# The next sequence's expert rows added up inside the expert phase of the one before, and Q stacks copied ahead of K stacks

## The edit

DVE's adding up and first norm (`combine`, `ahead_norm`) leave the head of the loop. For sequence 1 they stand ahead of the loop; for the others DVE does one or two tiles of them behind the quantisation of each tile from the third on in the last stage of the sequence before. ACT writes ZN ahead of the last norm of that stage. The sums now lie in `Xin` (upper half of V), ZN in Kh. The norm in the middle and the last one have their own buffers and semaphores. The loop runs three times and the fourth sequence is written out behind it. Within a sequence: all Q copies of a pair are issued ahead of its K copies, ACT writes X (the second norm) ahead of the V copies, PE computes the first V tile ahead of the first scores, POOL copies the scores' vector `svb`, and the ACT table for the norm is loaded one tile earlier.

```diff
-        R = OT[:, 0:2, :]...
+        R, ZN = Xin, Y2
-        ZN = OTf[:, 2 * S:4 * S]...
...
 # SyncE
-                    if p % 4 == 0:
-                        F["qkv"].wait(sp, b, p + 4)
+                    if p == NB:
+                        F["qkv"].wait(sp, b, 8)
...
+                    for dst, high, parts in ((Qs, Qh, (0, 1, 0)), (Ks, Kh, (0, 0, 1))):
+                        low = Ql if dst is Qs else Kl
+                        if p == 0:
+                            F["qkv"].wait(sp, b, 2 if dst is Qs else 4)
...
 # ACT
+            def ahead_norm(b, ahead):
+                F["ve"].wait(act, b, 1, ahead)
+                F["rs"].inc(act.activation(lnv[:, :, :], ve[:, :, :], ACT.Ln))
+                F["rs"].wait(act, b, 1, ahead)
+                F["rs"].inc(act.activation(y0[:, :, :], lnv[:, :, :], ACT.Exp, scale=-0.5))
+                F["nm"].wait(act, b, 1, ahead)
+                hold(act, "act")
+                for t in range(TT):
+                    F["zn"].inc(act.activation(ZN[:, t, :], R[:, t, :], ACT.Identity, scale=rstd[:, 1, t:t + 1], bias=nmr[:, 1, t:t + 1]))
...
-                ln_root(0, 2)
-                for t in range(TT):
-                    F["zn"].inc(scaled(ZN, R, 1, t))
                 turned(0, scale=True)
...
+                if more:
+                    ahead_norm(b, 1)
+                late_norm(1)
+
+            ahead_norm(0, 0)
+            with act.Fori(0, B - 1) as b:
+                sequence(b, True)
+            sequence(B - 1, False)
...
 # PE
+                values(0)
+                maxima(3)
                 F["qkv"].wait(pe, b, 8)
-                for t in range(TT):
-                    maxima(4 * (t + 1))
+                for t in range(1, TT):
+                    maxima(6 * t - 2)
                     values(t)
...
 # DVE
+            def combine(b, ahead, link, rows):
+                F["svc"].wait(dve, b, 1, ahead)
+                F["xin"].wait(dve, b, 16, ahead)
+                for t in rows:
+                    F[f"gat{t // 2}"].wait(dve, b, 64, ahead)
+                    hold(dve, "dve")
+                    F["y1"].inc(dve.scalar_tensor_tensor(R[:, t, :], Y1[:, t, :], svb[:, 0, t:t + 1], Xin[:, t, :], ALU.mult, ALU.add))
+                for t in rows:
+                    F["y1"].wait(dve, b, t + 1, ahead)
+                    F["y2"].inc(dve.scalar_tensor_tensor(R[:, t, :], Y2[:, t, :], svb[:, 1, t:t + 1], R[:, t, :], ALU.mult, ALU.add))
+                F["y2"].wait(dve, b, rows[-1] + 1, ahead)
+                hold(dve, "dve")
+                row_statistics(R, rows, link)
...
+                    if more and t >= 2:
+                        combine(b, 1, step, ((0, 1), (2,), (3,), (4,), (5,), (6, 7))[t - 2])
+                if more:
+                    ahead_norm(b, 1, step)
                 ffn_add(TT - 2)
                 ffn_add(TT - 1)
                 F["dr"].wait(dve, b, TT)
-                layer_norm(2, R2, None)
+                layer_norm(1, R2)
...
+            for rows in ((0, 1), (2,), (3,), (4,), (5,), (6, 7)):
+                combine(0, 0, step, rows)
+            ahead_norm(0, 0, step)
+            with dve.Fori(0, B - 1) as b:
+                sequence(b, True)
+            sequence(B - 1, False)
```

More of the change, by code:

```diff
@@ L60, in inc, with wait @@
         self.seen += times * by
-    def wait(self, eng, b, n):
-        eng.wait_ge(self.sem, b * self.per + n)
+    def wait(self, eng, b, n, ahead=0):
+        eng.wait_ge(self.sem, b * self.per + (ahead * self.per + n))
 class Count:
@@ L123, in transformer @@
         nmr = sb("nmr", [P, 2, TT])
+        vl = sb("vl", [P, TT])
+        ll = sb("ll", [P, TT])
+        yl = sb("yl", [P, TT])
+        tl = sb("tl", [P, TT])
+        rl = sb("rl", [P, TT])
+        nl = sb("nl", [P, TT])
         below = sb("below", [P, P])
@@ L171, in transformer @@
         rc = sb("rc", [P, 2, HEADS])
-        R = OT[:, 0:2, :].rearrange("p g s -> p (g s)").rearrange("p (t d) -> p t d", t=TT)
         Vf = V[:, :, :, :].rearrange("p k h c -> p (k h c)")
@@ L211, in transformer @@
         Kl = [OT[:, 2, :], Kl1[:, :]]
-        ZN = OTf[:, 2 * S:4 * S].rearrange("p (t d) -> p t d", t=TT)
         ON = [Pb[:, k, 0, 0:D] for k in range(2)]
@@ L250, in transformer @@
             **{f"gat{g}": 16 * 4 for g in range(4)}, xin=16, cp=1, svc=1, y1=TT, y2=TT,
-            ve=3, rs=6, nm=3, zn=TT, xn=TT * 2, xd=TT, vm=1, trp=4 + 4, xt=4 + 4,
+            ve=1, rs=2, nm=1, vel=2, rsl=4, nml=2, zn=TT, xn=TT, xa=TT, xd=TT, vm=1, trp=4 + 4, xt=4 + 4,
             qkp=8, qka=8, qkv=8, vp=TT, vv=TT, **{f"stk{k}": NP // NB * STK for k in range(NB)}, mrow=16 * 4 * NP,
@@ L256, in transformer @@
             xq=2, gup=TT, sg=TT, hh=TT, hq=TT, htp=TT, htv=TT, dp=TT, dr=TT,
-            outd=16, xfree=1, qsf=1, chain=0,
+            outd=16, xfree=1, qsf=1, ahead=0, chain=0,
         )
         F = {k: Flow(sem("f_" + k), v) for k, v in flows.items()}
-        CHAIN = 136
+        CHAIN, AHEAD = 130, 17
+        F["ahead"].per = AHEAD
         F["chain"].per = CHAIN
@@ L406, in _ @@
                     k = p % NB
-                    if p % 4 == 0:
-                        F["qkv"].wait(sp, b, p + 4)
+                    if p == NB:
+                        F["qkv"].wait(sp, b, 8)
                     if p >= NB:
                         F["bp"].wait(sp, b, 2 * KT * (p - NB + 1))
[L411 to L417, removed]
+                    for dst, high, parts in ((Qs, Qh, (0, 1, 0)), (Ks, Kh, (0, 0, 1))):
+                        low = Ql if dst is Qs else Kl
+                        if p == 0:
+                            F["qkv"].wait(sp, b, 2 if dst is Qs else 4)
+                        for a in range(2):
+                            h = 2 * p + a
+                            c, r = h // CH, (h % CH) * DH
+                            hi, lo = high[r:r + DH, c, :].bitcast(F32), low[c][r:r + DH, :].bitcast(F32)
+                            for row, part in enumerate(parts):
                                 at = ROW * a + row * DH
-                                F[f"stk{k}"].inc(sp.dma_start(dst[at:at + DH, k, :].bitcast(F32), src), by=16)
-                F["xn"].wait(sp, b, 2 * TT)
+                                F[f"stk{k}"].inc(sp.dma_start(dst[at:at + DH, k, :].bitcast(F32), lo if part else hi), by=16)
+                F["xa"].wait(sp, b, TT)
                 F["xd"].wait(sp, b, TT)
@@ L463, in _ @@
                 hold(pool, "pool")
-                for t in range(TT):
[L465 to L470, removed]
+                F["svc"].inc(pool.tensor_copy(svb[:, :, :], sv[:, bass.ds(b, 1), :, :].rearrange("p o k t -> p (o k) t")))
+                for g in range(TT // 2):
+                    for t in (2 * g, 2 * g + 1):
+                        for k, dst in enumerate((Y1, Y2)):
+                            F[f"gat{g}"].inc(pool.indirect_dma_start(
+                                dst[:, t, :], None, y_slot[:, :], bass.IndirectOffsetOnAxis(posb[:, k, t:t + 1], 0)), by=16)
+                F["xn"].wait(pool, b, TT)
                 hold(pool, "pool")
@@ L555, in _, with sequence, evac_o, late_norm @@
                     act.activation(dst, PS[0:rows, 1, 0:width], ACT.Copy).then_inc(s_wev, 1)
[L557 to L573, removed]
+            def ahead_norm(b, ahead):
[7 more added lines that the diff above has]
+                    F["zn"].inc(act.activation(ZN[:, t, :], R[:, t, :], ACT.Identity, scale=rstd[:, 1, t:t + 1], bias=nmr[:, 1, t:t + 1]))
+            def sequence(b, more):
+                def evac_o(p):
+                    F["pv"].wait(act, b, KT * (p + 1))
+                    F["ov"].inc(act.activation(OP[:, p, :], PS[:, 7, :], ACT.Copy))
+                def late_norm(i):
+                    F["vel"].wait(act, b, i + 1)
+                    F["rsl"].inc(act.activation(ll[:, :], vl[:, :], ACT.Ln))
+                    F["rsl"].wait(act, b, 2 * i + 1)
+                    F["rsl"].inc(act.activation(yl[:, :], ll[:, :], ACT.Exp, scale=-0.5))
+                    F["nml"].wait(act, b, i + 1)
+                    hold(act, "act")
+                    for t in range(TT // 2, TT):
+                        F["xa"].inc(act.activation(X[:, t, :], R2[:, t, :], ACT.Identity, scale=rl[:, t:t + 1], bias=nl[:, t:t + 1]))
                 def turned(base, scale=None):
@@ L596, in _ @@
                                                 bias=bqkv[:, w * DC + c:w * DC + c + 1]))
[L597 to L600, removed]
                 F["xfree"].wait(act, b, 1)
@@ L603, in _ @@
                 for t in range(TT):
-                    F["xn"].inc(scaled(X, R, 0, t))
+                    F["xn"].inc(act.activation(X[:, t, :], R[:, t, :], ACT.Identity, scale=rstd[:, 0, t:t + 1], bias=nmr[:, 0, t:t + 1]))
+                for t in range(TT):
+                    F["vp"].wait(act, b, t + 1)
+                    F["vv"].inc(act.activation(V[:, t, :, 0:DH], PS[:, 7 - 4 * (t % 2), 0:D].rearrange("p (h d) -> p h d", d=DH),
```

(88 more changed lines are left out.)

## The computation

```python
x = L0_attn_x
x = _layernorm(x + _L0_attn_ref(x, ...))       # state-space scan
x = _layernorm(x + _L0_ffn_ref(x, ...))        # top-2 of 8 experts
x = _layernorm(x + _L1_attn_ref(x, ...))       # 16 heads of 16, full softmax
x = _layernorm(x + _L1_ffn_ref(x, ...))        # FP4-quantised gate, up, down
...
def _L1_attn_ref(z, ...):
    zn = (z - mu) / jnp.sqrt(var + 1e-05) * ln_w + ln_b
    qkv = (zn @ W_qkv + b_qkv)...
    ...
    return z + out
def fp4_linear(x, w):
    xq = fp4_quant_dequant(x)                  # blocks of 16, scale = max / 6
    ...
h = jax.nn.silu(gate) * y
return fp4_linear(h, w_down)
```

## The kernel as it stood

| what | value |
|---|---|
| time, median of 3 | 1968.73 us |
| profiled execution: its time, its span | 1979.27 us, 1977.5 us |
| busy PE, DVE, ACT, POOL | 83%, 64%, 42%, 12% |
| granted TensorE clock, mean | 0.895 |
| chain that ended last | PE 62%, DVE 20%, issue 7%, ACT 3%, DMA 2% |
| between sequences 1 and 2, stretch 825 to 856 us | PE busy 8.37, DVE 17.36, ACT 9.17 of 31.00 us; clock 0.58 |
| the same, 856 to 870 us | PE busy 13.13 of 14.00 us; clock 0.72 |
| last stage of sequence 1, 735 to 825 us | PE busy 72.94, DVE 75.49 of 90.00 us; clock 0.89 |
| DVE at that border | 839.09 copy of the scores; 839.49 to 845.9 the 16 additions, 3.25 us for 8; to 849.6 statistics of 8 tiles, 1.4 us for 4 `BN_STATS`, 0.38 us for 4 aggregates; to 851.5 roots |
| first sequence | last gather issued 461.02, landed 2.65 us later; DVE additions L1274 from 464.58; first ZN 473.45 |
| SyncE at the border | 12 copies of the first pair of heads issued from 869.98 us, 0.63 us apart; scores (L837) start 879.34 |

### Its profile

One profiled execution on the slowest core, in us unless ns is written; L12 is line 12 of the kernel. 1 busy time (PEld: TensorE's weight loads), 2 busy tenths in 40 slices (PEclk: granted clock), 3 DMA queues, 4 the chain that ended last, 5 costly groups with the idle time before them and its releaser, 6 DMA issues.

```text
span 1977.5 us, 26054 instructions
## 1 busy us (share of the span) xinstructions
PE 1643.5 (83%) x7898; PEld 928.9 (47%) x7898; DVE 1266.4 (64%) x2492; ACT 822.6 (42%) x1231; POOL 246.0 (12%) x319
## 2 busy tenths in 40 slices
PE   5879999983899969669998694899996948999686
PEld 2758888871433336434332463433333624333354
DVE  3662332103899648759993686688928848997486
ACT  1302333322377742225777212266762133777421
POOL 0332222213001003000000030000001200010000
PEclk8979999995899989868998796899997957999898
DMA  3128776751322002022210020312000103220000
GB/s 116 64 78 261 244 230 226 233 165 49 61 34 34 2 0 64 7 56 42 34 17 2 1 64 23 64 23 36 10 1 30 35 23 65 34 34 2 0 1 22
DMA packets 86063, 122.97 MB, mean 62 GB/s; under 512 B 16458, under 2 KB 62668, under 8 KB 85916
## 3 DMA queue, kind: packets, MB, share of 16 engines
q1 hardware_dynamic: 73916, 97.79, 19.0%
q0 software_dynamic: 12000, 23.35, 4.2%
HBM read 76.71 MB, written 18.61 MB: 48 GB/s over the span
## 4 chain that ended last, share of the span: by engine, by line
PE 62%; DVE 20%; issue 7%; ACT 3%; DMA 2%; SPq 1%; POOL 1%; another core or an unknown queue 1%; DVEq 0%; ACTq 0%; POOLq 0%
PE PS L837 11%; PE PS L880 10%; DVE MX L1290 10%; PE PS L762 7%; PE PS L774 7%; PE PS L955 6%; PE PS L965 4%; PE PS L867 2%; PE PS L815 2%; DVE st L1237 2%; PE PS L922 1%; PE PS L713 1%; DMA Qs<-MR 1%; ACT Pb L612 1%; SPq L419 1%
## 5 line engine op out<-in xcount | busy, mean ns | idle before, releaser
L1290 DVE TENSOR_REDUCE MX<-PS 128x1 f32<-128x512 f32 x1024 | 635.9, 682 | 75.8 <-PE PS L837 73.8
L612 ACT ACTIVATE Pb<-PS 128x1024 f32<-128x1024 f32 x512 | 498.1, 1024 | 216.3 <-PE PS L867 215.8
L837 PE MATMUL PS<-Ks,Qs 48*128 48x512 f32 x1024 | 389.9, 482 | 45.6 <-DMA Ks<-OT 16.4
L837 PEld LDWEIGHTS PS<-Ks,Qs 48*128 48x128 f32 x1024 | 175.6, 196 | 363.2 <-DVE MX L1290 324.8
L867 PE MATMUL PS<-Qs,Ks 50*128 50x512 f32 x1024 | 308.6, 454 | 12.7 <-DMA Qs<-MR 6.9
L880 PE MATMUL PS<-Pb,V 128*32 128x512 f32 x2048 | 283.8, 627 | 2.8 <-ACT Pb L612 2.8
L867 PEld LDWEIGHTS PS<-Qs,Ks 50*128 50x128 f32 x1024 | 146.0, 195 | 67.6 <-ACT Pb L612 53.6
L482 POOL DMA_DIRECT2D Qs<-MR x128 | 66.1, 523 | 773.1 <-DVE MR L1303 386.3
L1219 DVE TENSOR_TENSOR V<-PS,V 128x512 f32<-128x512 f32 x39 | 27.0, 692 | 203.1 <-PE PS L774 203.0
L774 PE MATMUL PS<-Pb,OT 128*128 128x256 f32 x624 | 141.0, 379 | 0.0
L547 ACT ACTIVATE OT<-PS,b1t 128x256 f32<-128x256 f32 x156 | 65.5, 471 | 159.5 <-PE PS L762 159.5
(11 more groups left out here) (254 smaller groups left out, 1903.8 us busy)
## 6 DMA issues: line engine op xcount, KB each, us to landing
Pb<-W SPq DMA_DIRECT2D x78, 512.0 KB
y_slot<-V SPq DMA_DIRECT2D x39, 256.0 KB
Qs<-Qh SPq DMA_DIRECT2D x128, 64.0 KB, 2.4
Ks<-Kh SPq DMA_DIRECT2D x128, 64.0 KB, 2.4
V<-b SPq DMA_DIRECT2D x39, 128.0 KB
V<-x_mid POOLq DMA_DIRECT2D x4, 1024.0 KB
out<-X SPq DMA_DIRECT2D x4, 1024.0 KB, 4.9
OT<-xT SPq DMA_DIRECT2D x2, 1024.0 KB, 6.3
```

The source lines that it names most:

```text
L612: F["ex"].inc(act.activation(Pb[:, kt % 2, 2 * qh:2 * qh + 2, :], PS[:, 2 * qh:2 * qh + 2, :], ACT.Exp, scale=0.25))
L837: F["slp"].inc(pe.matmul(PS[:, slot_bank(i), :], Qs[rows, p % NB, t * P:(t + 1) * P], Ks[rows, p % NB, kh * HALF:(kh + 1) * HALF], start=T ...
L1290: F["sld"].inc(dve.tensor_reduce(MX[:, p % 2, a, t, kh:kh + 1], PS[:, slot_bank(i), :], AX.X, ALU.max))
```

## On the chip

Change in run time: -1.6%.

The changed kernel takes 1938.24 us (median of four runs, 1933.02 to 1943.46) beside 1969.48 us for the kernel before: a ratio of 0.984, 95% interval 0.982 to 0.987. A second comparison on another chip gave 1940.65 us beside 1968.44 us, 0.985 (0.983 to 0.988). The forecast was 1934 us.

The account below looks back on a forecast made before the run. PE stands nearly idle at three borders behind DVE's and ACT's serial work; DVE then bounds the last stage. Gains 24 + 11 + 4 = 39 us, less 4, give 1934 us, 8 times in 10 between 1920 and 1951.

Parts of the forecast that it names:

- Border: Between two sequences: QKV starts near 842.5 instead of 858.7 us, 16 us less a border, net 8 us, three times 24.
- Last stage: Last stage of a sequence: DVE becomes the bound, 49.5 us against 41.7, and the stage grows by about 8 us.
- The way to a slower time: Last stage: DVE's added work costs over 3 us a tile, 24 us a border against 19 gained, near 1980; slower 0.04.
- Q copies: Before the scores: Q copies start two QKV evacuations earlier, last K copy about 2.8 us earlier, four times, 11 us.
- First sequence: Start of the first sequence: sums and statistics follow the gathers tile by tile, ZN starts some 4 us earlier.
- Four us taken off: Allowance of 4 us for DVE and POOL meeting in the gathers and ACT's X tiles standing ahead of the V copies.

## Looking back

### Why the prediction held, and which of its terms did not

The main cause of the outcome: the next sequence's expert sums, statistics, first norm and ZN (the normed tiles that PE turns for the QKV products) no longer stand in series between two sequences. Before, 28.4 us went by from the last addition of one sequence to the first QKV product of the next, with PE nearly idle; after, 11.9, 11.9 and 11.0 us, which is 50.4 us less in three borders. The work moved made DVE the bound of the last feed-forward stage and gave back 19.1 us there. With 4.2 us at the start the profiled span fell by 35.8 us, the timed median by 31.2 (1969.48 to 1938.24). With the move alone, copies and V products left in their old order, the kernel took 1941.9 us, ratio 0.985 as with the whole change: within the runs' spread, all of the measured gain is the move's.

- **Border: with sums, statistics and ZN out of the way, QKV starts 16 us sooner.** Measured 16.5, 16.5 and 17.4. The mechanism was as told: ZN was written beside the down product, and the rest of the border is ACT's order, the output tiles X of the last norm ending 8.2 us behind the last addition, 0.8 us of issue, 2.8 us for the XT copies.
- **Last stage: DVE, with 1.8 us of added work for each inserted tile, becomes its bound, and it grows by 8 us.** Measured 5.8, 6.8 and 6.3. The mechanism holds: with the sums taken over 8 of 256 columns the tile's period fell from 9.74 to 8.96 us and three stages lost 15.2 us. The sizes were off in two directions. Against the last stage of sequence 4, which has neither sums nor gathers, the others are 9.1 to 9.6 us longer (72.6 against 81.7 to 82.3), more than forecast: an inserted tile cost 1.95 us, not 1.8, and PE's clock fell in the last tile (0.50 from 822 to 832 us, where it was 0.83 before). Six transposes took 1.54 us there after PE had been idle for 4.4 us, where they took 0.87 after 2.3 us idle before, and the last down product 5.58 instead of 4.69. But in the profile of the kernel before the same three stages were already 3.0 to 3.9 us longer than sequence 4's (72.4), 10.0 us in sum, with 9.7 to 11.0 us of ACT idle in each that the profile puts down to an unknown queue. The forecast had taken its period from a tile of sequence 4 and not counted that, and these waits are gone after. That execution was 9.8 us over the median of its kernel's timed runs; whether those runs had the waits, and whether the move took them away, is not shown.
- **The way to a slower time: over 3 us of added work a tile.** It didn't occur, at 1.95 us. Its 24 us a border were more than the forecast's own sum gives at 3 us a tile: 5 x 7.75 + 6 x 3 = 56.75 us against 41.7, or 15.
- **Q copies: issued ahead of the K copies, they let each sequence's scores, and all behind them, start 2.8 us sooner, 11 us in all. This step failed.** The first score did come 3.3 to 3.5 us sooner in each sequence, 13.7 us in all, more than forecast. But the step took the start of the scores for the thing that sets the end. The first transposed scores came 13.8 us later behind them, since the same change had spread the V products so that the last two stood, in PE's order, behind the end of the first pair: one ahead of the turn of the maxima, one ahead of the first transposed scores. That spacing stands in the diff, and the forecast gave it no price. With the old spacing put back, that stretch fell from 31.2 to 27.2 us in nearly every sequence, and the kernel took 1934.1 us on one chip and 1923.1 on another, there 17.5 us less than the whole change beside it. With only the old copy order put back it took 1953.3 us. So the gain was real and was paid back at once. The price comes from the order: from the ready maxima to the first transposed score the changed kernel took 10.55 us, the one with the old spacing 6.65 us in the same sequence, both at a granted clock of 0.50, and the two V products between them take some 2.07 us each. Ahead of the ready maxima, where the old spacing puts them, DVE was busy nearly throughout, and that part took 20.5 us with them (in seven of eight sequences) and 20.5 to 20.7 without.
- **First sequence: sums follow the gathers tile by tile, ZN some 4 us sooner.** Measured 4.2 from the start of the span. From the issue of the last gather to the first turning of ZN it was 13.1 us before and 8.6 to 8.8 us in the seven profiles with the move, so 4.3 to 4.5.
- **Four us taken off for DVE meeting POOL and for the X tiles.** No run shows this term. An addition standing alone took 0.48 us inside the stage, against a pace of 0.41 us when eight stood back to back. The X tiles ahead of the V copies held PE up once, for 0.29 us.

Thus the sum, 35 us, came near the 35.8 us of the spans by luck, as its errors offset each other: 11 us counted for the copies that did not come, against 5 us less lost in the last stages, 2 us more gained at the borders and the allowance of 4 us. The timed medians give 31.2 us. What the forecast had right beyond the number is the border and DVE as the new bound of the last stage.

The Trainium skill, "Trainium Architecture — The Big Picture", section "Inside one NeuronCore", says that each engine has its own instruction stream and that they meet only through semaphores. The trace agrees: the maxima to be turned were ready at 882.39 us, and PE still did a V product first, from 882.53, and their turn at 885.26. The page "TensorE: Matmul & The Clock Gate" of the Trainium skill, section "What's actually happening", gives TensorE two clock rates, chosen by how busy it has been of late; the trace agrees: in one last stage of the changed kernel six transposes took 0.88 us at a granted clock of 1.00, straight behind a down product, and 1.54 us at 0.50, behind 4.4 us of idle.

### What to carry to other kernels

Work that stands alone between two stages can be put into a stage whose engine has slack, and one pays for it only beyond that slack: here 12.7 to 12.8 us more DVE work in the stage made it 9.1 to 9.6 us longer than the stage without it (5.8 to 6.8 us longer than before) and freed 16.5 to 17.4. Compute the period of the receiving engine with the work in it before believing that it is free. When a wait is shortened, look down the chain to what next ends it, and at every product that the same edit shifts: filler on an in-order engine must run out before the moment at which the chain passes through that engine, not after it.

### What the runs showed of the hardware that was not expected

- In the row-maxima rhythm of attention DVE is the bound at 2.4 GHz and PE at 1.2 GHz. Four maxima take 2.48 us. At a granted clock of 1.00 they start every 2.70 us, with a wait of 0.22 us for PE before each four; at 0.50 (659 to 672.6 us in the first profile with the old V spacing, PE busy throughout) every 4.16 us, with a wait of 1.68 us. Over the 32 attention stages of eight profiles the length goes with the granted clock, if not strictly, from 178.3 us at 0.98 to 187.8 us at 0.92, and it changes from one execution to the next; sequence 3 has the longest stage in seven of the eight. Between the two profiles with the old V spacing alone the four stages differ by 5.5 us.
- ACT waited 6.1 + 3.6, 8.3 + 2.7 and 6.1 + 4.8 us in the last stages of sequences 1 to 3 of the kernel before, on what the profile calls remote (another core or an unknown queue), each time while the gathers were issued or just behind the last. The first of them, timeline of the kernel before:

```profile
786.37 0.76 ACT L640 ACTIVATE OT<-PS 128x704 f32<-128x704 f32 x1 [6.11 <-remote]
```

With the gathers issued from the same tile none of it is left in the changed kernel. What it was, these runs don't show.
